# Three chunks of probabilities per row transposed by TensorE instead of DMA, in row tiles 28 to 31

## The chip, the cores and the metric

One Trainium2 chip, one of its cores. The metric is the device time of one execution in microseconds (us), and lower is better. A profiled execution gives a span (first to last instruction) and its own device time.

## What is computed

Two graph layers over 4096 nodes with 512 features. Layer 0 is masked attention; layer 1 multiplies by the raw adjacency matrix.

```python
    h = jnp.maximum(_layernorm(x, axis=-1), 0.0)
    # layer 0
    node_att = jax.nn.softmax(h @ node_w, axis=0)
    g = h @ edge_w
    e = jnp.where(adj > 0, g @ g.T, NEG_BIG)
    edge_att = jax.nn.softmax(e, axis=1)
    x = x + adj * (node_att * edge_att) @ (h @ weight) + bias
    # layer 1
    h = jnp.maximum(_layernorm(x, axis=-1), 0.0)
    x = x + relu((adj @ h) @ weight1)
```

## The kernel before

The 4096 rows are 32 row tiles of 128 (called rows 0 to 31 here), the 4096 columns are 8 chunks of 512. Every engine has a program written out by hand; its order is the order of the code, and semaphores tie the engines together. Nothing is scheduled by a planner.

Every float32 operand of a large product is split into two float16 halves, "hi" (made by ScalarE, ACT) and "lo" (the rest, made by VectorE, DVE), and a product is three TensorE (PE) matmuls: hi*hi, hi*lo, lo*hi.

The attention phase has one step per row on each engine. Scores are symmetric, so for row i only the chunks from i // 4 on are computed; the others were transposed by earlier rows, stored in DRAM, and are loaded (`load_scores`, L430) straight into `probs`, the one row of scores and probabilities in SBUF. For rows 28 to 31 only chunk 7 is computed; chunks 0 to 6 are loaded, and nothing is transposed for later rows any more, so the two PSUM banks `scoresT_ps` (banks 3 and 6) are idle from then on.

For row i, DVE's step is: `make_x1(i-2)` (L1102, which needs all of row i-2's attention product); the masks (L1040, which add a penalty and take the maximum) of chunks 4 to 7, since chunks 0 to 3 were masked in the step before; row maximum; then per chunk c the product with the adjacency (`times_adj`, L1049) and the lo half (`p_lo_of`, L864). Between them stand layer 0's second layernorm (of row i-2), `y_lo_of(i-3)`, and the masks of the next row's chunks 0 to 3. ACT takes the exponentials in four parts (L687: chunk 0, chunk 1, chunks 2 and 3, chunks 4 to 7), and per chunk the hi half (`p_hi_of`, L727), with casts of the adjacency (L681) and `y_hi_of(i-3)` (L738) between. SyncE (SP) then issues for each chunk a DMA transpose of both halves out of a staging slot into `pT` (L448), and the load of the next row's scores into the chunk that has come free (L430); among these stand loads of adjacency halves (L409, 1 MB each), of x (L412), the transpose of h1 (L454) and the store of x1 (L459). A load of chunk c waits until `p_lo_of(i, c)` is done, since both halves are read out of `probs`.

PE's step i is one row ahead with the scores and one behind with the products: `make_scores(i, c)` (12 matmuls of 512 columns a chunk, L1241), then `add_products(i-1, c)` for c = 0 to 7 (12 matmuls a chunk, L1325), with `make_y(i-3)` (12 matmuls, L1241, from h1T) behind c = 2. The code of that loop:

```python
                for c in range((0, PASSED)[i == 1], CHUNKS if i else 0):
                    add_products(i - 1, c)
                    k = c - (0, PASSED)[i == 1]
                    ...
                    if c == 2 and i >= 3:
                        make_y(i - 3)
```

After row 31's step PE does `add_products(31, c)`, with `make_y(29)` behind c = 1 and `make_y(30)` behind c = 7, and then layer 1 (L1375), matmuls back to back to the end of the kernel.

Of the kernel before, what the change touches and what calls it, by code (L numbers as in the profile page):

```python
# [7 lines left out]
P = 128  # L8
N, D = 4096, 512
TILES = N // P  # L10
KD = D // P
CW = 512
CHUNKS = N // CW
# [13 lines left out]
P_SCALE = 256.0  # L27
# [3 lines left out]
SUPER = CW // P  # L31
# [65 lines left out]
def moved_total():  # L97
    return moved(TILES, first_moved(TILES))
# [19 lines left out]
H1_AFTER = 5  # L118


@functools.lru_cache(None)
def stages():

    turns = []
    for i in range(TILES):
        for c in range(CHUNKS):
            turns.append((i, c))
            if c == H1_AFTER and i >= 2:
                turns.append((i - 2, "h1"))
    turns += [(TILES - 2, "h1"), (TILES - 1, "h1")]  # L130
    used, holds, found = {}, {}, {}
    for n, turn in enumerate(turns):
        row = turn[0] if turn[1] != "h1" else min(turn[0] + 2, TILES - 1)
        slots = SLOTS[row // SUPER]
        slot = min(slots, key=lambda k: (used.get(k, -1), slots.index(k)))
        found[turn] = (slot, holds.get(slot))
        used[slot], holds[slot] = n, turn
    return found
# [25 lines left out]
def build_program(nc, x, adj, weight, bias, node_w, edge_w, weight1, out):  # L164
    f32, f16, bf16 = mybir.dt.float32, mybir.dt.float16, mybir.dt.bfloat16
    ALU, ACT, AX = mybir.AluOpType, mybir.ActivationFunctionType, mybir.AxisListType
# [10 lines left out]
    with ExitStack() as ctx:  # L177
# [3 lines left out]
        def sem(name):  # L181
            return ctx.enter_context(nc.semaphore(name))
# [5 lines left out]
        probs = sb("probs", [P, N], f32)  # L188
# [49 lines left out]
        pT = arena[:, 3:5].rearrange("p a n -> p (a n)").bitcast(f16).rearrange(  # L238
            "p (c h b n) -> p c h b n", c=CHUNKS, h=2, b=BPC)
# [38 lines left out]
        scoresT_ps = [banks[:, b, :] for b in (3, 6)]  # L278
# [43 lines left out]
        scoresT_made = sem("scoresT_made")  # L322
# [3 lines left out]
        pT_hi_made = sem("pT_hi_made")  # L326
# [37 lines left out]
        penalty_made = sem("penalty_made")  # L364
        loaded_in = [sem(f"loaded_in{c}") for c in range(CHUNKS - 1)]
        probs_made = sem("probs_made")
        pT_in = [sem(f"pT_in{c}") for c in range(CHUNKS)]
        odd_made = sem("odd_made")

# [3 lines left out]
        def _(sp):  # L373
# [68 lines left out]
            def transpose_probs(i, c):  # L442
                n = i * CHUNKS + c
                sp.wait_ge(pT_lo_made, n + 1)
                if n == 0:
                    sp.wait_ge(s_done, TILES)
                wait_from(sp, att_done, n - CHUNKS + 1)
                sp.dma_start_transpose(pT[:, c].rearrange("p h b n -> p (h b) n"),  # L448
                                       stage[stages()[i, c][0]].rearrange("p h n -> p (h n)")).then_inc(pT_in[c], 16)
# [27 lines left out]
            def step(i):  # L477
                if i >= 2:
                    store_x1(i - 2)
                if 0 < i < EARLY:  # L480
                    store_adj(i, 3)
                for c in range(3 if i in (1, 2) else first_moved(i), CHUNKS - 2):
                    store_scoresT(i, c)
                for c in range(CHUNKS):
                    transpose_probs(i, c)
                    if c == 0 and first_moved(i) < CHUNKS - 1:
                        store_scoresT(i, CHUNKS - 2)
                    if c == (4 if i else 2) and first_moved(i) < CHUNKS:
                        store_scoresT(i, CHUNKS - 1)
                    if c == H1_AFTER and i >= 2:  # L490
                        transpose_h1(i - 2)
                    if i == 0 and 2 <= c < 5:
                        store_scoresT(1, c - 2)
                    if i == 1 and c in (4, 5, 7):
                        store_scoresT(2, (4, 5, 7).index(c))
                    if i + 1 < EARLY and c in (3, 5, 7):
                        store_adj(i + 1, (c - 3) // 2)
                    if i + 1 < TILES and c < (i + 1) // SUPER:
                        load_scores(i + 1, c)
                    if mirrored(i + 1) and c == (i + 1) // SUPER:  # L500
                        load_mirror(i + 1)
                    if c == 2 and 2 * i + 3 < 2 * TILES:
                        load_adj(2 * i + 3)
                    if c == 6 and 2 * i + 4 < 2 * TILES:
                        load_adj(2 * i + 4)
                    if c == 4 and i >= 2:
                        next_x(i - 1)
# [116 lines left out]
        def _(act):  # L624
# [97 lines left out]

            def p_hi_of(i, c):
                n = i * CHUNKS + c
                act.wait_ge(probs_made, n + 1)
                slot = stage_free(i, c)
                nc.scalar.activation(stage[slot][:, 0], probs[:, c * CW:(c + 1) * CW], ACT.Copy,  # L727
                                     scale=P_SCALE).then_inc(pT_hi_made, 1)
# [132 lines left out]
        def _(dve):  # L861
# [189 lines left out]
            def p_lo_of(i, c):  # L1051
                n = i * CHUNKS + c
                dve.wait_ge(pT_hi_made, n + 1)
                to = stage[stages()[i, c][0]]
                lo_of(to[:, 1], probs[:, c * CW:(c + 1) * CW], P_SCALE, to[:, 0], pT_lo_made)

# [177 lines left out]
        def _(pe):  # L1234
# [10 lines left out]
            def transposed(bank, block_of, done, blocks=range(BPC)):  # L1245
                for b in blocks:
                    last = nc.tensor.transpose(bank[:, b * P:(b + 1) * P], block_of(b), ident[:, :])  # L1247
                last.then_inc(done, 1)
# [55 lines left out]
            def transpose_scores(i, c):  # L1304
                m = moved(i, c)
                pe.wait_ge(raw_made, m + 1)
                wait_from(pe, scoresT_made, m - 1)
                transposed(scoresT_ps[m % 2], lambda b: raw[:, b * P:(b + 1) * P], scoresT_done,
                           moved_blocks(i, c))

            def make_y(i):
                pe.wait_ge(h1T_in, (i + 1) * 16)
                wait_from(pe, y_lo_made, i)
                product(y_ps, lambda a, k: h1T[:, a, k, :], lambda b, k: w1_hl[:, b, k, :], y_done)

            def add_products(i, c):
                pe.wait_ge(pT_in[c], (i + 1) * 16)
                if c == 0:
                    wait_from(pe, x1_made, i - 1)
                    if i == 0:  # L1320
                        pe.wait_ge(s_lo_made, TILES)
                for b in range(BPC):
                    j = c * BPC + b
                    for m, (h, s) in enumerate(((0, s_hi), (0, s_lo), (1, s_hi))):
                        last = nc.tensor.matmul(att_ps[i % 2], pT[:, c, h, b, :], s[:, j, :], start=(j == 0 and m == 0),  # L1325
                                                stop=(j == TILES - 1 and m == 2))
                last.then_inc(att_done, 1)

            def step(i):
                R = i // SUPER  # L1330
                for c in range(R, CHUNKS):
                    if i == 0 and c == CHUNKS - 1:
                        pe.wait_ge(g_lo_made, GROUPS * KD)
                    make_scores(i, c)
                    if i == 1 and c == BPC + 2:
                        for k in range(PASSED):
                            add_products(0, k)
                    if i == 1 and c < 2:
                        transpose_scores(0, CHUNKS - 2 + c)
                    if c - 2 >= first_moved(i):  # L1340
                        transpose_scores(i, c - 2)
                    if i == 0 and c % 2:
                        support((GROUPS - 1) * GT + c // 2, 2, c // 2)
                    if i == 0 and c == 0:
                        pe.wait_ge(node_step, 2)
                        nc.tensor.matmul(y_ps[:, 0:P], node_row[:, :], ident[:, :], start=True, stop=True).then_inc(node_row_done, 1)
                    if i == 0 and c == 5:
                        pe.wait_ge(node_exp_made, 1)
                        nc.tensor.matmul(y_ps[:, 0:1], ones[:, :], node_sum[:, :], start=True, stop=True).then_inc(node_total_done, 1)
# [3 lines that stand above are left out]
                    if k == 0 and first_moved(i) < CHUNKS - 1:  # L1353
                        transpose_scores(i, CHUNKS - 2)
                    if k == 3 and first_moved(i) < CHUNKS:
                        transpose_scores(i, CHUNKS - 1)
                    if c == 2 and i >= 3:
                        make_y(i - 3)

# [88 lines left out]
```

## Time and profile before

| | us |
|---|---|
| median of 3 runs | 1801.26 (1801.19 to 1804.86) |
| device time of the profiled execution | 1797.18 |
| its span | 1795.4 |
| PE busy | 1767.3 (98%) |
| DVE busy | 986.6 (55%) |
| ACT busy | 722.7 (40%) |
| DMA queue that carries the data, share of 16 engines | 79.9% |
| rows 28 to 31 in PE's program | from 1207.8 into the span, to 1317 |

A matmul's record lasts 0.38 us, but the next one starts 0.216 us later; where the text counts PE's time it counts from start to start. "xN" is the number of merged instructions. A bracket such as [2.63 <-DMA h1T<-shared] is idle time of the engine just before the row, and what ended it. "SPq" is the time an issue of a DMA holds SP's queue.

### The profile page before, as it was taken

How to read it: one execution, taken by the hardware profiler on the slowest of the kernel's cores; microseconds unless marked ns; L12 is line 12 of the kernel's file. 1: busy time of each engine (PE TensorE's matmuls, PEld its weight loads, DVE VectorE, ACT ScalarE, POOL GpSimd, SP SyncE). 2: the span in 40 equal slices, each digit the busy share in tenths (PEclk: the TensorE clock that was granted, in tenths of full speed). 3: DMA queues.
4: the chain of work that ended last, by engine and by line, in shares of the span. 5: the costliest groups of instructions: out<-in, count | busy, mean ns of one | idle time of the engine just before them, and what ended most of it. 6: DMA issues, size and time to landing. Idle time of an engine off the chain costs nothing.

```text
span 1795.4 us, 23426 instructions
## 1 busy us (share of the span) xinstructions
PE 1767.3 (98%) x8522; PEld 841.3 (47%) x8522; DVE 986.6 (55%) x2106; ACT 722.7 (40%) x1133; POOL 70.7 (4%) x80
## 2 busy tenths in 40 slices
PE   6999999999999999999999999999899999999999
PEld 3444455445544444444444444444344444444444
DVE  7776466566566666766666667776751333330000
ACT  3333555444445554546446454554421222230000
POOL 1000000000000000000000000000000000000000
PEclk9999999999999999999999999999999999999999
DMA  5434299877777789997998999999989999999300
GB/s 199 99 78 111 75 223 223 206 181 187 186 187 186 197 209 214 225 223 194 216 219 198 237 220 221 235 241 223 248 178 270 300 319 319 311 314 223 88 18 24
DMA packets 596316, 360.07 MB, mean 201 GB/s; under 512 B 470768, under 2 KB 535024, under 8 KB 583920
## 3 DMA queue, kind: packets, MB, share of 16 engines
q1 hardware_dynamic: 596208, 358.69, 79.9%
q8 instruction: 60, 0.98, 0.2%
q14 instruction: 48, 0.39, 0.1%
HBM read 161.22 MB, written 82.05 MB: 135 GB/s over the span
## 4 chain that ended last, share of the span: by engine, by line
PE 83%; DVE 6%; issue 4%; ACT 3%; SPq 2%; DMA 2%; POOL 0%; DVEq 0%; ACTq 0%; POOLq 0%
PE banks L1241 29%; PE banks L1325 26%; PE banks L1375 25%; PE banks L1247 3%; ACT probs L687 2%; SPq L448 1%; DMA probs<-scores_scratch 1%; DVE probs L1049 1%; DVE shared L864 1%; DVE probs L1040 1%; DMA x_sb<-in_x 1%; ACT shared L727 0%; DVE shared L1010 0%; DVE scoresT_sb L864 0%; DVE gT_lo L864 0%
## 5 line engine op out<-in xcount | busy, mean ns | idle before, releaser
L1325 PE MATMUL banks<-s_hi,arena 128*128 128x512 f16 x2048 | 627.4, 379 | 0.0
L1325 PE MATMUL banks<-s_lo,arena 128*128 128x512 f16 x1024 | 388.1, 379 | 0.0
L1325 PEld LDWEIGHTS banks<-s_hi,arena 128*128 128x128 f16 x2048 | 200.3, 98 | 233.4 <-issue 0.2
L864 DVE SCALAR_TENSOR_TENSOR shared<-probs,shared 128x512 f16<-128x512 f32 x236 | 163.9, 698 | 92.9 <-ACT shared L727 92.8
L1241 PE MATMUL banks<-gT_hi,gT_lo 128*128 128x512 f16 (+1 forms) x576 | 209.7, 366 | 0.0
L1241 PE MATMUL banks<-gT_lo,gT_hi 128*128 128x512 f16 (+1 forms) x576 | 209.7, 366 | 0.0
L1241 PE MATMUL banks<-gT_hi 128*128 128x512 f16 (+1 forms) x576 | 209.4, 366 | 0.0
L1049 DVE TENSOR_TENSOR probs<-probs,arena 128x512 f32<-128x512 f32 x256 | 175.8, 687 | 42.2 <-ACT probs L687 41.8
L727 ACT ACTIVATE shared<-probs 128x512 f16<-128x512 f32 x236 | 145.4, 628 | 124.8 <-DMA arena<-shared 109.6
L1375 PE MATMUL banks<-gT_hi,arena 128*128 128x512 f16 x512 | 194.0, 379 | 0.0
L1375 PE MATMUL banks<-gT_lo,arena 128*128 128x512 f16 x512 | 194.0, 379 | 0.0
L1375 PE MATMUL banks<-gT_hi,s_hi 128*128 128x512 f16 x512 | 194.0, 379 | 0.0
L1375 PE MATMUL banks<-gT_lo,s_hi 128*128 128x512 f16 x512 | 194.0, 379 | 0.0
L687 ACT ACTIVATE probs<-probs,neg_max 128x512 f32<-128x512 f32 (+2 forms) x128 | 145.7, 1143 | 62.4 <-DVE neg_max L1135 62.4
L1040 DVE CUSTOM_DVE_ANT_0 probs<-banks,shared 128x512 f32<-128x512 f32 (+3 forms) x144 | 93.8, 656 | 111.3 <-PE banks L1241 107.2
L1197 DVE TENSOR_REDUCE odd_half<-s_lo 128x1 f32<-128x2048 uint16 x32 | 73.2, 2286 | 148.4 <-DMA s_lo<-in_adj 148.4
L1325 PEld LDWEIGHTS banks<-s_lo,arena 128*128 128x128 f16 x1024 | 100.2, 98 | 113.2
L695 ACT ACTIVATE shared<-banks 128x512 f32<-128x512 f32 (+2 forms) x130 | 73.3, 564 | 192.3 <-PE banks L1247 156.7
L681 ACT ACTIVATE shared<-arena 128x1024 bf16<-128x1024 f32 x128 | 133.9, 1047 | 25.9 <-DMA adj_scratch<-shared 17.5
L830 ACT ACTIVATE shared<-s_lo 128x2048 bf16<-128x2048 f32 x32 | 61.1, 1911 | 166.9 <-DMA s_lo<-in_adj 166.9
L1205 DVE TENSOR_TENSOR s_lo<-s_lo,probs 128x512 f32<-128x512 f32 x32 | 22.1, 692 | 181.9 <-ACT s_lo L837 169.9
L1241 PE MATMUL banks<-w_hl,h1T 128*128 128x512 f16 x384 | 89.8, 384 | 6.4 <-DMA h1T<-shared 6.3
(99 smaller groups left out, 1660.6 us busy)
## 6 DMA issues: line engine op xcount, KB each, us to landing
arena<-in_adj SPq DMA_DIRECT2D x64, 1024.0 KB, 6.3
s_lo<-in_adj SPq DMA_DIRECT2D x32, 1024.0 KB, 9.6
scores_scratch<-scoresT_sb SPq DMA_DIRECT2D x112, 256.0 KB, 2.7
probs<-scores_scratch SPq DMA_DIRECT2D x112, 256.0 KB, 3.6
adj_scratch<-shared SPq DMA_DIRECT2D x64, 256.0 KB, 5.7
adj_scratch<-shared SPq DMA_DIRECT2D x32, 512.0 KB, 5.0
x_sb<-in_x SPq DMA_DIRECT2D x32, 256.0 KB, 3.4
x_scratch<-x_sb SPq DMA_DIRECT2D x32, 256.0 KB, 5.9
```

What stands on the lines that cost most here:

```text
L681: nc.scalar.activation(adj_16[:, q % 2], ring[n % RING][:, q % 2 * QW:(q % 2 + 1) * QW], ACT.Copy).then_inc(adj_16_made, 1)
L687: nc.scalar.activation(piece, piece, ACT.Exp, bias=neg_max[:, :], scale=1.0 / E_SCALE, accum_out=chunk_sum[:, i % 2, g:g + 1]).then_inc(ex ...
L695: nc.scalar.activation(raw[:, a:CW], score_ps[computed(i, c) % SCORE_BANKS][:, a:CW], ACT.Copy).then_inc(raw_made, 1)
L727: nc.scalar.activation(stage[slot][:, 0], probs[:, c * CW:(c + 1) * CW], ACT.Copy, scale=P_SCALE).then_inc(pT_hi_made, 1)
L830: nc.scalar.activation(late_16[:, n % 2], late_adj[n % 2], ACT.Copy).then_inc(late_16_made, 1)
L864: nc.vector.scalar_tensor_tensor(out=to, in0=src, scalar=scale, in1=hi, op0=ALU.mult, op1=ALU.subtract).then_inc(made, 1)
L1040: nc.vector.tensor_tensor_reduce(piece[:, a:CW], piece if c < R else score_ps[computed(i, c) % SCORE_BANKS][:, a:CW], penalty[:, c // 2 % ...
L1049: nc.vector.tensor_tensor(piece, piece, ring[n % RING][:, c % 4 * CW:(c % 4 + 1) * CW], ALU.mult).then_inc(probs_made, 1)
L1197: nc.vector.tensor_reduce(out=odd_half[:, k:k + 1], in_=late_adj[n % 2].bitcast(mybir.dt.uint16)[:, 0:2 * HALF:2], axis=AX.X, op=ALU.max). ...
L1241: last = nc.tensor.matmul(bank, stationary(a, k), moving(b, k), start=(k == 0 and n == 0), stop=(k == KD - 1 and n == 2))
L1325: last = nc.tensor.matmul(att_ps[i % 2], pT[:, c, h, b, :], s[:, j, :], start=(j == 0 and m == 0), stop=(j == TILES - 1 and m == 2))
L1375: last = nc.tensor.matmul(banks[:, slot * GT + t, :], adjT_grp[slot][t][:, j * P:(j + 1) * P], y[:, place(j), :], start=(j == 0 and m == 0 ...
```

## The change

In rows 28 to 31, chunks 0, 1 and 2 of the probabilities no longer go through staging and a DMA transpose. PE transposes the float32 chunk from `probs` into one of the two `scoresT_ps` banks (four 128 by 128 blocks a chunk), ACT writes the hi half from there into `pT`, DVE the lo half. The transposes of row i's chunk c stand in PE's step i right behind `add_products(i-1, c)`. They wait for the product with the adjacency (`probs_made`) and for the bank. `add_products(i, c)` waits for the lo half instead of a DMA.

```diff
+def by_tensor(i, c):
+    return i >= TILES - SUPER and c < 3
@@ SP, step(i)
                 for c in range(CHUNKS):
-                    transpose_probs(i, c)
+                    if not by_tensor(i, c):
+                        transpose_probs(i, c)
@@ ACT
             def p_hi_of(i, c):
                 n = i * CHUNKS + c
+                if by_tensor(i, c):
+                    k = (i - TILES + SUPER) * 3 + c
+                    act.wait_ge(pT_done, k + 1)
+                    nc.scalar.activation(pT[:, c, 0].rearrange("p b n -> p (b n)"), scoresT_ps[k % 2], ACT.Copy,
+                                         scale=P_SCALE).then_inc(pT_hi_made, 1)
+                    return
@@ DVE
             def p_lo_of(i, c):
                 n = i * CHUNKS + c
                 dve.wait_ge(pT_hi_made, n + 1)
+                if by_tensor(i, c):
+                    lo_of(pT[:, c, 1].rearrange("p b n -> p (b n)"), scoresT_ps[((i - TILES + SUPER) * 3 + c) % 2], P_SCALE,
+                          pT[:, c, 0].rearrange("p b n -> p (b n)"), pT_lo_made)
+                    return
@@ PE
+            def transpose_probs(i, c):
+                k = (i - TILES + SUPER) * 3 + c
+                pe.wait_ge(probs_made, i * CHUNKS + c + 1)
+                if k < 2:
+                    pe.wait_ge(scoresT_made, moved_total())
+                else:
+                    r, b = TILES - SUPER + (k - 2) // 3, (k - 2) % 3
+                    pe.wait_ge(pT_lo_made, r * CHUNKS + b + 1)
+                transposed(scoresT_ps[k % 2], lambda b: probs[:, c * CW + b * P:c * CW + (b + 1) * P], pT_done)
+
             def add_products(i, c):
-                pe.wait_ge(pT_in[c], (i + 1) * 16)
+                if by_tensor(i, c):
+                    pe.wait_ge(pT_lo_made, i * CHUNKS + c + 1)
+                else:
+                    pe.wait_ge(pT_in[c], (i + 1) * 16)
@@ PE, step(i), behind add_products(i - 1, c)
+                    if by_tensor(i, c):
+                        transpose_probs(i, c)
```

PE's program before, in row 28's step: the end of the row's scores (L1241) and the first chunk of row 27's product (L1325, out of `pT` in the arena, times `s_hi` and `s_lo`), which runs on into the second chunk.

```order
L1241 MATMUL banks<-gT_hi,gT_lo 128x512
L1325 MATMUL banks<-s_hi,arena 128x512
L1325 MATMUL banks<-s_lo,arena 128x512
L1325 MATMUL banks<-s_hi,arena 128x512 x2
L1325 MATMUL banks<-s_lo,arena 128x512
L1325 MATMUL banks<-s_hi,arena 128x512 x2
L1325 MATMUL banks<-s_lo,arena 128x512
L1325 MATMUL banks<-s_hi,arena 128x512 x2
L1325 MATMUL banks<-s_lo,arena 128x512
L1325 MATMUL banks<-s_hi,arena 128x512 x2
```

The same place now (lines have moved: L1259 was L1241, L1356 was L1325, L1265 was L1247, the transpose on PE).

```order
L1259 MATMUL banks<-gT_hi,gT_lo 128x512
L1356 MATMUL banks<-s_hi,arena 128x512
L1356 MATMUL banks<-s_lo,arena 128x512
L1356 MATMUL banks<-s_hi,arena 128x512 x2
L1356 MATMUL banks<-s_lo,arena 128x512
L1356 MATMUL banks<-s_hi,arena 128x512 x2
L1356 MATMUL banks<-s_lo,arena 128x512
L1356 MATMUL banks<-s_hi,arena 128x512 x2
L1356 MATMUL banks<-s_lo,arena 128x512
L1356 MATMUL banks<-s_hi,arena 128x512
L1265 MATMUL banks<-ident,probs 128x128 x4
L1356 MATMUL banks<-s_hi,arena 128x512
```

The four transposes of row 28's chunk 0 now stand 12 matmuls behind the row's scores, in front of everything else that PE does in the step.

SP's program before, at the start of row 28's step: it begins behind the store of x1 (L459); L448 is a transpose of probabilities, L430 a load of row 29's scores, L409 a load of an adjacency half.

```order
L459 DMA x_scratch<-x_sb 128x512
L448 DMA_TRANSPOSE arena<-shared 128x8x128
L430 DMA probs<-scores_scratch 128x512
L448 DMA_TRANSPOSE arena<-shared 128x8x128
L430 DMA probs<-scores_scratch 128x512
L448 DMA_TRANSPOSE arena<-shared 128x8x128
L430 DMA probs<-scores_scratch 128x512
L409 DMA arena<-in_adj 128x2048
L448 DMA_TRANSPOSE arena<-shared 128x8x128
L430 DMA probs<-scores_scratch 128x512
```

And now (L466 was L459, L437 was L430, L416 was L409, L455 was L448):

```order
L466 DMA x_scratch<-x_sb 128x512
L437 DMA probs<-scores_scratch 128x512 x3
L416 DMA arena<-in_adj 128x2048
L455 DMA_TRANSPOSE arena<-shared 128x8x128
L437 DMA probs<-scores_scratch 128x512
```

Three transposes are gone from the front of the step; the order of the rest is the same.

## Rows read from the trace of the kernel before

**Rows 1.** Waits of PE, 1100 to 1500 us: us in total, times, longest.

```profile
PE banks L1241 <- DMA h1T<-shared: 6.3, 3, 3.0
```

**Rows 2.** Stretches: length, busy us (count) per engine, PE clock, DMA share, GB/s.

```profile
1209.00:1238.00 29.00, 29.00 (x137) 13.15 (x135) 21.28 (x52) 14.40 (x23) 1.82 (x2) 1.00 0.97 232
...
1296.00:1325.00 29.00, 25.67 (x111) 10.94 (x109) 20.35 (x47) 12.82 (x21) 3.08 (x3) 0.94 0.83 178
```

**Rows 3.** PE's timeline: start, duration, line, operands, count, idle before and its end.

```profile
1207.77 0.38 PE L1241 MATMUL banks<-gT_hi 128*128 128x512 f16 x1
...
1210.36 0.38 PE L1325 MATMUL banks<-s_hi,arena 128*128 128x512 f16 x1
...
1233.67 0.38 PE L1241 MATMUL banks<-gT_hi 128*128 128x512 f16 x1
...
1273.02 2.76 PE L1241 MATMUL banks<-w_hl,h1T 128*128 128x512 f16 x12 [2.63 <-DMA h1T<-shared]
...
1302.05 4.45 PE L1241 MATMUL banks<-w_hl,h1T 128*128 128x512 f16 x12 [2.95 <-DMA h1T<-shared]
...
1325.36 2.76 PE L1241 MATMUL banks<-w_hl,h1T 128*128 128x512 f16 x12 [0.73 <-DMA h1T<-shared]
```

**Rows 4.** DVE's timeline: the first adjacency products of rows 28, 29, 30 and 31.

```profile
1221.04 1.40 DVE L1049 TENSOR_TENSOR probs<-probs,arena 128x512 f32<-128x512 f32 x2 [0.88 <-ACT probs L687]
...
1250.80 1.40 DVE L1049 TENSOR_TENSOR probs<-probs,arena 128x512 f32<-128x512 f32 x2 [0.88 <-ACT probs L687]
...
1279.20 1.40 DVE L1049 TENSOR_TENSOR probs<-probs,arena 128x512 f32<-128x512 f32 x2 [0.88 <-ACT probs L687]
...
1307.92 1.40 DVE L1049 TENSOR_TENSOR probs<-probs,arena 128x512 f32<-128x512 f32 x2 [0.88 <-ACT probs L687]
```

**Rows 5.** PE's timeline around one transposed chunk in row 27's step.

```profile
1196.97 0.60 PE L1247 MATMUL banks<-ident,shared 128*128 128x128 f32 x4
1197.41 0.38 PE L1325 MATMUL banks<-s_hi,arena 128*128 128x512 f16 x1
```

**Rows 6.** DVE's timeline: x1 and last masks of row 29; x1 of row 31.

```profile
1243.80 0.75 DVE L1102 SCALAR_TENSOR_TENSOR x_sb<-banks,row_fac,x_sb 128x512 f32<-128x512 f32 x1 [2.20 <-issue]
...
1246.38 0.42 DVE L1010 TENSOR_SCALAR shared<-shared 128x1024 bf16<-128x1024 bf16 x1
...
1248.22 0.69 DVE L1040 CUSTOM_DVE_ANT_0 probs<-probs,shared 128x512 f32<-128x512 f32 x1 [1.41 <-DMA probs<-scores_scratch]
...
1248.84 0.69 DVE L1040 CUSTOM_DVE_ANT_0 probs<-banks,shared 128x512 f32<-128x512 f32 x1
...
1343.81 0.75 DVE L1102 SCALAR_TENSOR_TENSOR x_sb<-banks,row_fac,x_sb 128x512 f32<-128x512 f32 x1 [9.95 <-PE banks L1325]
```

**Rows 7.** ACT's timeline: row 28's hi halves of chunks 0 to 2; y of row 29.

```profile
1222.75 0.61 ACT L727 ACTIVATE shared<-probs 128x512 f16<-128x512 f32 x1
...
1225.26 0.61 ACT L727 ACTIVATE scoresT_sb<-probs 128x512 f16<-128x512 f32 x1
...
1226.72 0.61 ACT L727 ACTIVATE scoresT_sb<-probs 128x512 f16<-128x512 f32 x1
...
1328.16 0.60 ACT L738 ACTIVATE gT_hi<-banks 128x512 f16<-128x512 f32 x1 [5.72 <-PE banks L1241]
```

**Rows 8.** SP's timeline: row 28's transpose of chunk 4, load of chunk 6.

```profile
1234.00 3.97 SPq L448 DMA_TRANSPOSE arena<-shared  x1
...
1244.29 0.59 SPq L430 DMA_DIRECT2D probs<-scores_scratch  x1
```

**Rows 9.** Stretches of 1 us behind PE's waits of 2.63 and 2.95 us.

```profile
1303.00:1304.00 1.00, 1.00 (x3) 0.30 (x2) 1.00 (x5) 0.00 (x0) 0.00 (x0) 0.50 1.16 262
...
1273.00:1274.00 1.00, 0.98 (x5) 0.51 (x6) 0.86 (x3) 0.00 (x0) 0.00 (x0) 1.00 1.06 256
```

**Rows 10.** PE's timeline at its first work, behind 12.43 us of idle.

```profile
12.43 3.58 PE L1247 MATMUL banks<-ident,arena 128*128 128x128 f32 x16 [12.43 <-DVE arena L899]
15.84 2.31 PE L1241 MATMUL banks<-probs,shared 128*128 128x512 f16 x9
```

More of the change, by code:

```diff
@@ L126, in stages @@
         for c in range(CHUNKS):
-            turns.append((i, c))
+            if not by_tensor(i, c):
+                turns.append((i, c))
             if c == H1_AFTER and i >= 2:
@@ L366, in build_program @@
         probs_made = sem("probs_made")
+        pT_done = sem("pT_done")
         pT_in = [sem(f"pT_in{c}") for c in range(CHUNKS)]
@@ L484, in step @@
                 for c in range(CHUNKS):
-                    transpose_probs(i, c)
+                    if not by_tensor(i, c):
+                        transpose_probs(i, c)
                     if c == 0 and first_moved(i) < CHUNKS - 1:
```

## The prediction, made before the changed kernel ran

> **What bounds the kernel now.** I read the page's busy table first: TensorE (PE) is busy for 98% of the span, so a change is worth what it adds to or takes from PE's program and its waits. The waits of PE come next [rows 1]: from 1100 to 1500 us PE waits three times, 6.3 us in all, each time for h1T in front of make_y. Then the stretches [rows 2]: DMA is 0.97 busy in a row of 29 us, and only towards row 31 does PE fall short of full. The timeline places the waits [rows 3]: 2.63 us in row 30's step, 2.95 in row 31's, 0.73 in front of y(29), which starts at 1325.36. Behind y(29) PE waits for nothing, so I carry the sum up to that start; what it moves by, the end moves by.
>
> The view that decides is how far PE is ahead of the softmax. Let p(i) be the moment at which chunk 0 of row i is multiplied by the adjacency. [Rows 4] show pairs of products of 1.40 us, so one is done 0.70 behind the row's start: p(28) = 1221.7, p(29) = 1251.5, p(30) = 1279.9, p(31) = 1308.6. PE starts row 28's scores at 1207.77 and has them at 1210.36 [rows 3], 12 matmuls in 2.59 us (0.216 each). Until now PE needed nothing of row i in step i.
>
> **What the change removes.** Twelve DMA transposes of 256 KB, off SP and the DMA engines. No PE wait of today is for them, only for h1T, which is behind them in SP's queue. The three waits, 6.3 us, could go. So could the cost of the clock behind the second of them: y(28) takes 4.28 us from start to start (1302.05 to 1306.33) where 2.59 is normal, the granted clock being 0.50, the 1.2 GHz level, from 1303 on [rows 3, 9]: 1.7 us.
>
> **What it adds on PE.** Twelve chunks of four transposes. [Rows 5]: four of the same kind hold PE from 1196.97 to 1197.41, 0.44 us. 12 x 0.44 = 5.3 us. On ACT and DVE the same number of instructions of the same size; reading from PSUM costs no more there (0.60 for y's half against 0.61 [rows 7]).
>
> The rule that bears on this price is in the Trainium skill, "TensorE: Matmul & The Clock Gate", Part 4: PE-mode transpose, which gives about 275 ns for one 128 by 128 transpose inside a kernel. By it a chunk would cost 1.1 us, 0.66 more, some 8 us more over the twelve. The trace agrees with it for one record's length but not for the pitch, which is 0.11 us [rows 5], and the pitch is what PE's queue pays.
>
> **The wait that it adds.** In step i the transposes of chunk 0 stand behind the scores and one chunk of products. PE gets there in row 28 at 1210.36 + 2.59 = 1212.95; the data is there at p(28) = 1221.7. PE stands for **8.7 us** with everything behind it in its queue: seven chunks of row 27's product, y(25) and row 29's scores. Nothing earlier in that softmax depends on PE any more, so p(28) does not move. A stall this long drops the clock: behind 12.43 us of idle PE's first 16 transposes take 3.41 us (12.43 to 15.84), 0.213 each against 0.11 [rows 10, 5], 1.7 us lost, the same as behind 2.95 us. I take 1.7 us for row 28.
>
> From p(i) on, PE's step is fixed: three transposed chunks (1.32), seven chunks of products and y, 96 matmuls (20.72). So row i-1's product is complete at p(i) + 22.04, and then a new loop closes. DVE's make_x1(i-1) stands first in step i+1 and waits for that product: 0.31 us later, as in [rows 6] (PE's last matmul ended at 1343.50 by the pitch, DVE starts at 1343.81). From there to the last mask: 2.9 us to the third mask (1243.80 to 1246.38 for all but the second penalty, and of its 0.42 I count 0.3, as short DVE instructions overlap), 0.62 for the third, so 3.5. From the last mask's start to p: 1248.84 to 1251.5 [rows 6, 4], 2.65. The loop is 22.04 + 0.31 + 3.5 + 2.65 = **28.5 us** a row. Row 30's scores, 2.59 us, are ready well before the last mask needs them, and PE reaches the next transposes 22.04 + 5.18 = 27.2 behind p(i), so it stands another 1.3 us in rows 29, 30 and 31.
>
> **The loads beside this loop.** Today's rows take 29.8, 28.4 and 28.7 us [rows 4], set by the load of chunk 6, issued at 1244.29 [rows 8] and ending DVE's wait at 1248.22 [rows 6]. Two things move it. PE transposes chunk 2 at p + 0.44 + 2.59 + 0.44 + 2.59 to p + 6.5; with 0.20 from PE to ACT (y ended at 1327.96, ACT at 1328.16 [rows 3, 7]) its hi half starts at p + 6.7 instead of p + 5.0 (1226.72), and DVE's half 0.75 later than now (ACT used to have the hi half some 1 us before DVE came to it). In row 28, with the slow clock, the delay is some 2.4. Against it SP is rid of three transposes. They lay in front of the part of the step in which SP is behind (SP is held from chunk 3 on, above all for 3.97 us by chunk 4's transpose [rows 8], behind the 1 MB load), so only the queue's being emptier helps. I take 1 to 2.7 us of gain. The two about cancel or gain: the loads allow 27 to 28.7 us a row, and the loop of 28.5 sets the pace.
>
> **The sum.** p(31) = 1221.7 + 1.7 + 3 x 28.5 = 1308.9, about where it is now. But from p(31) to y(29) PE has the step (22.04), two chunks of row 31's product (5.18): 27.2 us. y(29) starts at 1336.1 instead of 1325.36: **+10.7 us**. In PE's own account: stalls 8.7 + 3 x 1.3 = 12.6, transposes 5.3, clock 1.7 against 1.7, waits -6.3, together 11.6. A wait in the trace is counted from the end of the last matmul, 0.38 behind its start, where the next would have started 0.216 behind it; three waits are thus 0.5 us longer in PE's account, which leaves 11.1, and 0.4 of rounding. h1T(29) is there by 1325 and no longer waited for; y(30) is 15.5 us behind y(29) and moves along. On the median: 1801.26 + 10.7 = **1812.0 us** (the profiled execution, 1797.18, would be 1807.9; the difference of 4.1 between it and the median is carried along).
>
> **Rivals.** (a) *The clock does not fall at the 8.7 us stall*: +9.0, 1810.3. For it: the 2.63 us wait left the clock at 1.00 [rows 9]; against: both longer idles did not. (b) *The loads set the pace.* If chunk 4's transpose is held as long as now, DVE's delay of 0.75 stays in each row and 2.4 in row 28: p(31) = 1308.6 + 3.9 = 1312.5, +14.3, 1815.6. Against: three transposes fewer in a DMA queue that was 0.97 busy. (c) *The clock falls in every row*, at each stall of 1.3 us: three times 1.7 on top, +15.8, 1817. Against: 2.63 us did no harm. The Trainium skill has this as a rule ("TensorE: Matmul & The Clock Gate", HAM oscillation: a TensorE that waits for data between bursts pays for the slow clock again each time); the trace shows it for one of the waits and not for another. (d) *Faster*: the transposes find their data ready, so PE pays 5.3 and is given back 6.3 + 1.7: -2.7, 1798.6. It needs p(28) at or before 1212.95, 8.7 us earlier than it is, or PE that much later; row 29 would be worse, its scores started at 1233.67 and p(29) was 1251.5. It turns on PE's lead over the softmax, which is the surest number here. (e) *About nothing*: the stall comes but the relieved loads give most of it back; only if the loop were below 26 us a row.
>
> **How the numbers follow.** Forecast, +9.5 to +12.5: 0.60. (a) 0.10, (b) 0.15, (c) 0.07, (d) 0.04, (e) 0.04. The forecast, (a) and (b) hold 0.85; with (b)'s end and 1.5 us for the spread of a median of three, the range is 1807 to 1817. A measurement can tell about 0.2%, 3.6 us, from no change: faster 0.04, same 0.04, slower 0.92.
>
> **What would show it.** In the changed kernel's waits PE must have a new entry in front of the transposes: one of 8 to 9 us in row 28 at about 1213, and three of 1 to 2 us, released by DVE's adjacency product. No wait for h1T. The granted clock at 0.50 for some 3 us behind the long stall. DVE's make_x1 in rows 29 to 31 released by PE. Rows 28 to 31 at 28.5 us each. Wrong would be: PE's wait in row 28 under 5 us, a pitch of the transposes above 0.11, or the later stalls growing.

## The result and the profile after

| | before | after |
|---|---|---|
| median of 4 runs, us | 1801.22 (1798.68 to 1804.86) | 1817.33 (1815.68 to 1817.72) |
| ratio | | 1.0086, 95% interval 1.0071 to 1.0102 |
| span of the profiled execution, us | 1795.4 | 1815.4 |
| mean granted clock of TensorE (PE) | 0.999 | 0.995 |

The change makes the kernel slower, by 16.1 us between the medians. The forecast was 10.7 us and 1812.0; the measured median lies 0.3 us above the top of the range. (The median of before is of one run more than in the table ahead of the prediction.)

First the waits of PE, of the changed kernel, 1100 to 1500 us (us in total, times, longest), against [rows 1]:

```profile
PE banks L1265 <- DVE probs L1063: 15.7, 4, 9.8
```

The three waits for h1T are gone, and four waits of the transposes (L1265) for DVE's adjacency product (L1063) stand in their place. PE's timeline shows where, against [rows 3] (start, duration, line, operands, count, idle before and what ended it):

```profile
1210.60 0.38 PE L1259 MATMUL banks<-gT_hi 128*128 128x512 f16 x1
...
1225.78 1.12 PE L1265 MATMUL banks<-ident,probs 128*128 128x128 f32 x4 [9.84 <-DVE probs L1063]
...
1257.27 0.66 PE L1265 MATMUL banks<-ident,probs 128*128 128x128 f32 x4 [1.89 <-DVE probs L1063]
...
1287.25 0.66 PE L1265 MATMUL banks<-ident,probs 128*128 128x128 f32 x4 [2.56 <-DVE probs L1063]
...
1317.74 0.66 PE L1265 MATMUL banks<-ident,probs 128*128 128x128 f32 x4 [1.37 <-DVE probs L1063]
...
1345.01 2.75 PE L1259 MATMUL banks<-w_hl,h1T 128*128 128x512 f16 x12
```

The first row is the start of row 28's scores, the last the start of y(29). The whole span is 20.0 us longer, but 2.8 us of that lie ahead of row 28, where the change does nothing (1210.60 against 1207.77). So I compare the **stretch** from the start of row 28's scores to the start of y(29): 134.4 us now, 117.6 before (1325.36 - 1207.77), 16.8 more.

DVE's timeline of the changed kernel, against [rows 4, 6]: the first adjacency products (L1063) of the four rows, and make_x1 (L1120) and the mask of chunk 6 (L1054) in front of rows 29, 30 and 31.

```profile
1225.03 1.40 DVE L1063 TENSOR_TENSOR probs<-probs,arena 128x512 f32<-128x512 f32 x2 [0.88 <-ACT probs L695]
...
1250.35 0.75 DVE L1120 SCALAR_TENSOR_TENSOR x_sb<-banks,row_fac,x_sb 128x512 f32<-128x512 f32 x1 [3.54 <-PE banks L1356]
...
1253.95 0.69 DVE L1054 CUSTOM_DVE_ANT_0 probs<-probs,shared 128x512 f32<-128x512 f32 x1 [0.72 <-DMA probs<-scores_scratch]
...
1256.52 1.40 DVE L1063 TENSOR_TENSOR probs<-probs,arena 128x512 f32<-128x512 f32 x2 [0.88 <-ACT probs L695]
...
1279.67 0.75 DVE L1120 SCALAR_TENSOR_TENSOR x_sb<-banks,row_fac,x_sb 128x512 f32<-128x512 f32 x1 [3.42 <-PE banks L1356]
...
1283.93 0.69 DVE L1054 CUSTOM_DVE_ANT_0 probs<-probs,shared 128x512 f32<-128x512 f32 x1 [1.39 <-DMA probs<-scores_scratch]
...
1286.51 1.40 DVE L1063 TENSOR_TENSOR probs<-probs,arena 128x512 f32<-128x512 f32 x2 [0.88 <-ACT probs L695]
...
1311.34 0.75 DVE L1120 SCALAR_TENSOR_TENSOR x_sb<-banks,row_fac,x_sb 128x512 f32<-128x512 f32 x1 [3.61 <-PE banks L1356]
...
1314.42 0.69 DVE L1054 CUSTOM_DVE_ANT_0 probs<-probs,shared 128x512 f32<-128x512 f32 x1 [0.20 <-DMA probs<-scores_scratch]
...
1317.00 1.40 DVE L1063 TENSOR_TENSOR probs<-probs,arena 128x512 f32<-128x512 f32 x2 [0.88 <-ACT probs L695]
```

p(i), 0.70 behind each start of L1063, is 1225.7, 1257.2, 1287.2 and 1317.7: the rows take 31.5, 30.0 and 30.5 us. make_x1 is now released by PE, as forecast, but behind it DVE waits once more, for the load of chunk 6: 0.72, 1.39 and 0.20 us.

Why that load is late is in SP's timeline of the changed kernel. The first row below is PE's, the last matmul of chunk 3 of row 28's product and the first of chunk 4; then SP's transposes of row 29's chunks 3, 4 and 5, of h1 and of chunk 6, and the load of chunk 6.

```profile
1268.78 0.59 PE L1356 MATMUL banks<-s_hi,arena 128*128 128x512 f16 x2
```

```profile
1269.24 1.24 SPq L455 DMA_TRANSPOSE arena<-shared  x1
...
1271.84 1.24 SPq L455 DMA_TRANSPOSE arena<-scoresT_sb  x1
...
1274.67 1.25 SPq L455 DMA_TRANSPOSE arena<-scoresT_sb  x1
1276.03 1.79 SPq L461 DMA_TRANSPOSE h1T<-shared  x1
...
1278.54 1.24 SPq L455 DMA_TRANSPOSE arena<-shared  x1
1279.82 0.56 SPq L437 DMA_DIRECT2D probs<-scores_scratch  x1
```

Chunk 3's last matmul starts at 1268.78 and lasts 0.38, to 1269.16; SP issues at 1269.24. DVE's lo half of that chunk was there at 1267.72, 1.5 us earlier. The next issues come 2.6 and 2.8 us apart; PE's pace of one chunk is 2.59 (12 x 0.216), and ahead of the last of them SP also waited for the load of x. From the transpose of chunk 5 on, SP issues one after the other, up to the load of chunk 6. The releaser is the wait `wait_from(sp, att_done, n - CHUNKS + 1)` in SP's `transpose_probs`: the transpose of row i's chunk c may not overwrite `pT` before PE has used row i-1's chunk c. Before the change PE was far enough ahead in these rows for this not to end last, and chunk 4's transpose was held in the queue instead [rows 8]. Now SP's transposes of chunks 3 to 5 are paced by PE.

The clock, in stretches of 1 us behind the stalls of 9.84 and 2.56 us (length, busy per engine, granted clock, DMA share, GB/s), against [rows 9]:

```profile
1227.00:1228.00 1.00, 1.00 (x4) 0.33 (x3) 0.47 (x2) 1.00 (x2) 0.00 (x0) 0.50 0.00 0
...
1289.00:1290.00 1.00, 1.00 (x4) 0.39 (x3) 1.00 (x2) 1.00 (x1) 0.00 (x0) 0.50 0.33 127
```

0.50 is the 1.2 GHz level. PE's first chunk of products behind the long stall took 4.35 us instead of 2.59, and its four transposes 0.91 instead of 0.44: 2.2 us lost; in row 30 the same chunk took 4.27, 1.7 us lost. So the sum in PE's program is 9.8 + 1.9 + 2.6 + 1.4 of stalls, 5.3 of transposes and 2.2 us more of slow clock than before (3.9 against 1.7), less 6.3: 16.9, and the stretch grew by 16.8.

### The profile page after: what moved, and what is told of

Same layout as the page of the kernel before. It is cut to its first block, busy times and chain, and to the rows that moved or that the text cites. A ratio compares the mean times of both kernels' runs of the same rounds, so it can differ in the third digit from the quotient of the medians.

```text
span 1815.4 us, 23498 instructions
## 1 busy us (share of the span) xinstructions
PE 1777.0 (98%) x8570; PEld 849.1 (47%) x8570; DVE 985.7 (54%) x2106; ACT 723.2 (40%) x1133; POOL 70.6 (4%) x80
## 4 chain that ended last, share of the span: by engine, by line
PE 81%; DVE 6%; DMA 4%; issue 4%; ACT 3%; SPq 2%; POOL 0%; DVEq 0%; ACTq 0%; POOLq 0%
PE banks L1259 27%; PE banks L1356 26%; PE banks L1408 24%; PE banks L1265 3%; DMA probs<-scores_scratch 2%; ACT probs L695 1%; DMA arena<-shared 1%; DVE shared L878 1%; SPq L455 1%; DVE probs L1063 1%; DVE probs L1054 1%; DMA x_sb<-in_x 1%; ACT shared L741 0%; DVE shared L1024 0%; SPq L461 0%
## 5 line engine op out<-in xcount | busy, mean ns | idle before, releaser
L1356 PE MATMUL banks<-s_hi,arena 128*128 128x512 f16 x2048 | 631.3, 380 | 0.0
L1356 PE MATMUL banks<-s_lo,arena 128*128 128x512 f16 x1024 | 389.5, 380 | 0.0
L1356 PEld LDWEIGHTS banks<-s_hi,arena 128*128 128x128 f16 x2048 | 201.1, 98 | 234.0 <-issue 3.0
L1259 PE MATMUL banks<-gT_hi 128*128 128x512 f16 (+1 forms) x576 | 210.0, 367 | 1.1 <-DVE chunk_max L1054 1.1
L1259 PE MATMUL banks<-gT_lo,gT_hi 128*128 128x512 f16 (+1 forms) x576 | 210.5, 367 | 0.0
L1259 PE MATMUL banks<-gT_hi,gT_lo 128*128 128x512 f16 (+1 forms) x576 | 210.4, 367 | 0.0
L878 DVE SCALAR_TENSOR_TENSOR shared<-probs,shared 128x512 f16<-128x512 f32 x228 | 157.4, 694 | 90.1 <-ACT shared L741 89.9
L1063 DVE TENSOR_TENSOR probs<-probs,arena 128x512 f32<-128x512 f32 x256 | 175.5, 686 | 43.4 <-ACT probs L695 43.0
L741 ACT ACTIVATE shared<-probs 128x512 f16<-128x512 f32 x228 | 140.6, 628 | 130.4 <-DMA arena<-shared 115.2
L1054 DVE CUSTOM_DVE_ANT_0 probs<-banks,shared 128x512 f32<-128x512 f32 (+3 forms) x144 | 93.8, 656 | 114.4 <-PE banks L1259 110.2
L1356 PEld LDWEIGHTS banks<-s_lo,arena 128*128 128x128 f16 x1024 | 100.5, 98 | 113.0 <-issue 1.3
L851 ACT ACTIVATE s_lo<-banks 128x512 f32<-128x512 f32 x32 | 18.6, 588 | 181.4 <-PE banks L1408 181.4
```

Of the source, the lines that this page charges most:

```text
L878: nc.vector.scalar_tensor_tensor(out=to, in0=src, scalar=scale, in1=hi, op0=ALU.mult, op1=ALU.subtract).then_inc(made, 1)
L1054: nc.vector.tensor_tensor_reduce(piece[:, a:CW], piece if c < R else score_ps[computed(i, c) % SCORE_BANKS][:, a:CW], penalty[:, c // 2 % ...
L1063: nc.vector.tensor_tensor(piece, piece, ring[n % RING][:, c % 4 * CW:(c % 4 + 1) * CW], ALU.mult).then_inc(probs_made, 1)
L1259: last = nc.tensor.matmul(bank, stationary(a, k), moving(b, k), start=(k == 0 and n == 0), stop=(k == KD - 1 and n == 2))
```

## The experiments

Theory A: the cost is the place of the wait. PE loses its lead over the softmax and is left with its work behind p(31). Theory B: the cost is the transposing and the longer way from PE over ACT to DVE. C and D are stated where they are tested. "Stretch" is as above, from each run's one profile; p(28) itself lies 11.1 to 16.2 us behind the start of row 28's scores in these profiles without any change ahead of it, so a stretch is good to some 2 us. Ratios are from the timed runs, each against runs of the kernel before made beside it.

The change also deals the staging slots anew, over the DMA transposes that are left (`stages()`, not in the diff above). The later place and the run without transposes carry that too; no run tests it alone.

**The waits without the transposes.** On the kernel before:

```diff
@@ PE, step(i), behind add_products(i - 1, c)
+                    if i >= TILES - SUPER and c < 3:
+                        pe.wait_ge(probs_made, i * CHUNKS + c + 1)
```

> The kernel before, with nothing but TensorE's three waits for the adjacency products of row i's chunks 0, 1, 2 put where the change has them (behind chunk 0, 1, 2 of row i-1's product, rows 28 to 31); the DMA transposes stay and TensorE transposes nothing. I measure from the start of row 28's scores to the start of y(29): 117.6 us before, 134.4 after the change. Theory A (the cost is the place of the wait: TensorE loses its lead over the softmax, and is left with 25.9 us of work behind p(31)): 126 to 129 us, that is +9 to +11 us on the kernel. Theory B (the cost is the transposing itself, on TensorE and in the longer way from TensorE over ACT to DVE): under 122 us, +0 to +4.

Ratio 1.0066 (1.0049 to 1.0083), +12 us, stretch 128.9. PE's waits from 1200 to 1400 us:

```profile
PE banks L1325 <- DVE probs L1049: 14.7, 4, 7.2
```

Slightly above what A expected, and none of these chunks is transposed on PE here. Three quarters of the change's cost come with its waits alone. The stretch is 3.9 to 5.5 us under those of the change's two profiles (the second is below); the transposes are 5.3.

**The transposes without the waits.** On the kernel before:

```diff
+                    if i >= TILES - SUPER and c < 3:
+                        j = (i - TILES + SUPER) * 3 + c
+                        ...
+                        for b in range(BPC):
+                            last = nc.tensor.transpose(scoresT_ps[j % 2][:, b * P:(b + 1) * P], ident[:, :], ident[:, :])
```

> The kernel before, with 48 transposes of the constant identity put into TensorE's program where the change has its own, without any wait on the softmax; the DMA transposes stay. It does 5.3 us more work on TensorE and nothing else. Theory A: TensorE's waits for h1T shrink by nearly as much, stretch 117.6 to 120 us, kernel +0 to +2. Theory B: 123 us and more, +5 or more.

Ratio 1.0017 (1.0004 to 1.0029), +3 us, between 1 and 5. In its profile PE waits nowhere in these rows and the stretch is 114.0, but p(28) is there only 11.1 us behind the scores; the timed runs count more. 5.3 us of work cost about 3, more than A's 0 to 2 by the middle of the interval and under B's 5.

**Row 31 only.** On the changed kernel (and the counts that go with it):

```diff
-    return i >= TILES - SUPER and c < 3
+    return i == TILES - 1 and c < 3
```

> The change in row 31 only (3 chunks, 12 transposes, 1.3 us of TensorE instead of 5.3). Theory A: TensorE reaches the transposes of row 31 some 15 us before p(31), stands there, and the whole lead is lost at once: stretch 127 to 130 us, +9 to +12 us with the slow clock behind the stall. Theory B (a cost for each row): a quarter of the change's 16.8, stretch 122, +4.

Ratio 1.0068 (1.0052 to 1.0085), +12 us, stretch 129.3, for a quarter of the transposes. PE's timeline at row 31's transposes:

```profile
1307.30 1.11 PE L1265 MATMUL banks<-ident,probs 128*128 128x128 f32 x4 [14.66 <-DVE probs L1063]
```

The stall is 14.7 us, where 15 was expected from the lead that PE has by then. B is out as the main cause: the cost does not go by the number of transposes.

**The same transposes, later in PE's step:**

```diff
-                    if by_tensor(i, c):
-                        transpose_probs(i, c)
                     if c == 2 and i >= 3:
                         make_y(i - 3)
+                    if i >= TILES - SUPER and c == 3:
+                        transpose_probs(i, 0)
+                        transpose_probs(i, 1)
+                    if i >= TILES - SUPER and c == 4:
+                        transpose_probs(i, 2)
```

> The change with the same transposes later in TensorE's step: those of chunks 0 and 1 behind chunk 3 of row i-1's product, that of chunk 2 behind chunk 4, where TensorE by the trace of before arrives 2 us or less ahead of p(i). Theory A: the long stall is gone (waits for the adjacency product under 3 us each), the loads come up to 2 us later a row: stretch 117 to 122 us, -1 to +4. Theory B: as the change, 131 us or more, +14 or more.

Ratio 0.9987 (0.9978 to 0.9997), -2.3 us; stretch 114.6, with no wait of PE from 1200 to 1400 us. Its stretches (columns as in [rows 2]):

```profile
1238.00:1267.00 29.00, 29.00 (x141) 13.90 (x140) 22.77 (x56) 14.33 (x24) 1.81 (x2) 1.00 0.91 220
1267.00:1296.00 29.00, 28.95 (x140) 13.69 (x139) 22.52 (x56) 15.51 (x24) 1.81 (x2) 1.00 0.91 231
```

PE is full, the clock stays at 1.00. The same instructions, moved by three chunks of products and y, turn +16 into -2. The load of chunk 6 of the next row goes out 20.2, 20.4 and 19.8 us behind p(28), p(29) and p(30) here; in the change it was 24.5, 22.6 and 23.8, before 22.6, 21.5 and 22.0. The rows take 27.3, 27.6 and 26.5 us, PE's own 27.2.

**Row 28 only.** On the changed kernel (and the counts that go with it):

```diff
-    return i >= TILES - SUPER and c < 3
+    return i == TILES - SUPER and c < 3
```

> The change in row 28 only. TensorE stands for the same 8 to 10 us, but rows 29 to 31 are as before, and there the kernel before had 6.8 us of waits for h1T and 1.7 us of slow clock that a later TensorE no longer has. Theory A (only the lead that is missing at p(31) costs): from the start of row 28's scores to y(29) 120 to 124 us (117.6 before), +3 to +6 on the kernel. Rival C (a TensorE that is late slows the softmax itself, because SyncE's transposes of chunks 3 to 7 wait until TensorE has used the chunk of the row before): the softmax rows 29 to 31 stay at 30 us and more each, stretch 127 or more, +10.

Ratio 1.0028 (1.0016 to 1.0040), +5 us, stretch 120.9. The stall is there in full (9.06 us), yet the stretch is only 3.3 us longer than before: most of the stall is won back in rows 29 to 31, where PE now waits for nothing. C holds for one row and not for the next two. Behind PE's stall SP's chunk 3 of row 28 goes out 13.3 us behind p(28) (9.8 before), DVE waits 2.23 us for chunk 6's load, and row 29 takes 32.2 us (31.5 in the change). Then, with the later rows' transposes back on DMA, rows 30 and 31 take 29.2 and 28.4 us, and SP's chunk 3 goes out 10.1 and 9.8 us behind p(29) and p(30), nearly as before, unpaced. So C as stated, all three rows slow, is out: it works in the rows in which PE is late.

**The stalls filled with matmuls.** On the changed kernel, behind the wait for the bank:

```diff
-                pe.wait_ge(probs_made, i * CHUNKS + c + 1)
...
+                if c == 0:
+                    for _ in range(36 if k == 0 else 6):
+                        nc.tensor.matmul(scoresT_ps[k % 2], w1_hl[:, 0, 0, 0:P], w1_hl[:, 0, 1, :], start=True, stop=True)
+                pe.wait_ge(probs_made, i * CHUNKS + c + 1)
```

> The change, with TensorE kept busy during part of its stalls: 36 matmuls of 512 columns on constant data (7.8 us) in front of row 28's wait and 6 (1.3 us) in front of those of rows 29 to 31, into the idle bank; their results are not used. If the slow clock behind the stalls is a cost of its own (2.2 us in row 28, 1.7 in row 30 of the profile after the change), the granted clock stays at 1.00 and the kernel gains 2 to 4 us against the change, +12 to +14 against before. If the clock costs nothing, because another wait ends last, it stays at +16.

Ratio 1.0078 (1.0059 to 1.0097), +14 us, at the upper end of what the clock's cost would give. The mean granted clock is 1.000, the longest wait 1.31 us. Its stretch of 130.2 is best held against the second profile of the change (below), whose p(28) lies as far behind the scores (13.5 us): 132.8, so 2.6 us for the clock; in that profile PE lost 1.3 us in row 28 and 1.6 in row 30 to it. By the timed runs alone the two intervals overlap. This run also shows what is left without the clock: rows of 29.6, 29.8 and 30.0 us, where I had forecast 28.5. DVE's make_x1 and mask of chunk 6 in front of its row 30:

```profile
1273.49 0.75 DVE L1120 SCALAR_TENSOR_TENSOR x_sb<-banks,row_fac,x_sb 128x512 f32<-128x512 f32 x1 [3.90 <-PE banks L1359]
...
1277.57 0.69 DVE L1054 CUSTOM_DVE_ANT_0 probs<-probs,shared 128x512 f32<-128x512 f32 x1 [1.20 <-DMA probs<-scores_scratch]
```

The 1.20 us, 0.99 in front of row 29, are the load of chunk 6 again.

**No transposes of these chunks at all** (both halves, ACT's and DVE's, go from `probs` untransposed into `pT`, and PE's transposes are left out; the products get other values). On the changed kernel, ACT's part of it:

```diff
-                    act.wait_ge(pT_done, k + 1)
-                    nc.scalar.activation(pT[:, c, 0].rearrange("p b n -> p (b n)"), scoresT_ps[k % 2], ACT.Copy,
+                    act.wait_ge(probs_made, n + 1)
+                    act.wait_ge(att_done, n - CHUNKS + 1)
+                    nc.scalar.activation(pT[:, c, 0].rearrange("p b n -> p (b n)"), probs[:, c * CW:(c + 1) * CW], ACT.Copy,
```

> The kernel before, without any transpose of chunks 0 to 2 in rows 28 to 31, on DMA or TensorE: the halves are written untransposed from the probabilities into pT, so those products are of other values. It leaves the transposes' work out and shows the most that taking them off SyncE and DMA can be worth. Theory A: the relief is real, TensorE's waits for h1T go and nothing takes their place: stretch 104 to 112 us, -5 to -9 on the kernel. Rival D (the DMA relief is worth nothing, the loads set the pace anyway): 116 us and more, -1 to 0.

Ratio 0.9975 (0.9962 to 0.9989), -4.5 us, between -2 and -7; stretch 108.9 and no wait of PE. The relief of SP and DMA is real, and D is out. The profiled execution (1789.8) was the fastest of ten, so the stretch flatters.

**y in front of the transposes.** On the changed kernel:

```diff
+                    if i >= TILES - SUPER and c == 0:
+                        make_y(i - 3)
                     if by_tensor(i, c):
                         transpose_probs(i, c)
-                    if c == 2 and i >= 3:
+                    if c == 2 and 3 <= i < TILES - SUPER:
                         make_y(i - 3)
```

> The change, with y(i-3) in TensorE's program in front of the transposes instead of behind those of chunk 2, in rows 28 to 31: 2.6 us of work move into the stall, and everything behind the transposes comes 2.6 us earlier against p(i), the chunks for which SyncE's transposes wait included. Theory A with rival C: the stretch shrinks by 2.6 behind p(31) and by 1 to 2.6 a row, 134.4 to 125 to 129 us, +8 to +12 on the kernel. If the rows' pace were set by the loads alone: 131 to 132, +13.

Ratio 1.0037 (1.0025 to 1.0050), +6.7 us, stretch 123.8. Better than either reading: moving 2.6 us of PE's work per row ahead of the wait gave 9 of the 16 us back. PE's waits, 1200 to 1400 us:

```profile
PE banks L1265 <- DVE probs L1063: 3.6, 2, 3.1
PE banks L1259 <- DMA h1T<-shared: 2.2, 1, 2.2
```

Rows 29 to 31 take 29.1, 28.0 and 27.3 us. The 3.1 us are row 28's; with the work gone from behind p(i), the later stalls go but for 0.52 us in row 30.

This run also takes PE's pace off SP in rows 29 and 30. SP's timeline of row 29, the transpose of chunk 3 and the load of chunk 6:

```profile
1263.91 1.24 SPq L455 DMA_TRANSPOSE arena<-shared  x1
...
1274.40 0.56 SPq L437 DMA_DIRECT2D probs<-scores_scratch  x1
```

PE has used chunk 3 of row 28 by 1262.73, DVE's lo half is there at 1263.88, and SP issues behind that, 10.5 us behind p(29) (1253.38) instead of 12.0. The load of chunk 6 goes out 21.0 us behind p(29) and 20.5 behind p(30), where the change had 22.6 and 23.8.

**Fewer chunks, at the later place.** On the changed kernel, chunks 0 and 1 (and the counts that go with it; the transposes behind each chunk are gone):

```diff
-    return i >= TILES - SUPER and c < 3
+    return i >= TILES - SUPER and c < 2
...
+                    if i >= TILES - SUPER and c == 3:
+                        for b in range(2):
+                            transpose_probs(i, b)
```

> Chunks 0 and 1 only, both behind chunk 3 of row i-1's product, rows 28 to 31: 3.5 us of transposes on TensorE instead of 5.3, two transposes a row off SyncE instead of three. If TensorE's program is the bound in these rows once the stall is gone (it waited nowhere in the profile of the version with three chunks), this gains up to 1.8 us on that one: -2 to -5 us against before. If taking SyncE's third transpose away was what kept the waits for h1T at nothing, they return and it is at -2 or worse.

Ratio 0.9999 (0.9987 to 1.0011): no change, less gain than expected. And chunk 0 alone, the same edit with 1 for 2:

> Chunk 0 only, behind chunk 3 of row i-1's product: 1.8 us on TensorE, one transpose a row off SyncE. By the same two readings: -2 to -6 us against before if TensorE's program is the bound, 0 if the waits for h1T are back at 5 us or more.

Ratio 1.0002 (0.9992 to 1.0013). In their profiles PE waits again in these rows, 3.6 us with two chunks, all for the adjacency product, and 7.2 with one (6.0 of it for the adjacency product, 1.2 for h1T), since the softmax's rows take 29 us once more. So PE's work is not the bound with two, and the gain came only with the third chunk taken off SP.

**The change, and the later place, once more:**

> The change itself, once more, beside the others of this call: +14 to +17 us. In its profile SyncE's transpose of chunk 3 must again be issued some 0.2 us behind the end of TensorE's chunk 3 of the row before (theory A with C), and DVE wait for the load of chunk 6 behind make_x1 in at least two of rows 29 to 31.

> The version with the three chunks' transposes behind chunks 3 and 4, once more, to see whether -2.3 us holds: -1 to -4 against before.

The change: 1.0104 (1.0087 to 1.0121), +18.7 us, a little more than expected, stretch 132.8 (from the fastest of its four executions, so it flatters). The later place: 0.9982 (0.9971 to 0.9993), -3.2 us. The version with the later place beats both kernels in both of its comparisons. In the second profile of the change SP's chunk 3 of row 29 goes out at 1264.07, 12.0 us behind p(29) (1252.06), as it does in the first (1269.24 against 1257.22), and 9.8 before; DVE's waits for chunk 6's load behind make_x1 are 1.37, 1.03 and 0.87 us. Its stalls:

```profile
1252.10 0.66 PE L1265 MATMUL banks<-ident,probs 128*128 128x128 f32 x4 [2.54 <-DVE probs L1063]
...
1281.74 1.11 PE L1265 MATMUL banks<-ident,probs 128*128 128x128 f32 x4 [2.20 <-DVE probs L1063]
```

## Why the prediction was right and wrong

- **The stall in row 28**: forecast 8.7 us at 1213, measured 9.84 us from 1216 on and 8.23 from 1213 on in the two profiles. Right, and shown to be the main cause by the waits alone (+12) and by the later place (-2.3 and -3.2).
- **The account from p(31) on**: forecast 27.2 us from p(31) to y(29), measured 27.3 (1317.7 to 1345.01). Right.
- **The price of the transposes**: 0.44 us a chunk at full clock holds (row 28's third chunk: 1234.06 to 1234.50); with one row changed the cost was as high as with the waits alone. The rule in the Trainium skill, "TensorE: Matmul & The Clock Gate", PE-mode transpose, of some 275 ns each, fits the length of one record and again not the pitch: four merged records last 0.60 us [rows 5], three pitches of 0.11 and one length of 0.27.
- **make_x1 closes a loop with PE**: right; make_x1 is released by PE in rows 29 to 31 (DVE's timeline above).
- **"The loads beside this loop"** is the step that failed. I let SP's step run from DVE's lo halves alone, and took from the shorter queue that the loads allow 27 to 28.7 us a row. But SP's transposes of chunks 3 to 7 also wait until PE has used the row before's chunk. The diff does not touch that wait, and in the rows of before it did not end last, so none shows it; it is in the code of `transpose_probs`. Rows 29 to 31 took 31.5, 30.0 and 30.5 us instead of 28.5, and DVE waited 0.72, 1.39 and 0.20 us behind make_x1 for chunk 6's load (1.37, 1.03, 0.87 in the second profile). The wait was not taken away in a run of its own: that needs a second `pT`. What supports it: in the changed kernel SP's transposes of chunks 3 to 5 follow PE's last matmul of that chunk by 0.08 or 0.09 us in eight of nine cases (in the ninth SP was held by the load of x); the same pace is there with the waits alone, where chunk 3 of rows 28 and 29 goes out 12.2 and 12.4 us behind p(28) and p(29); and where PE is on time, at the later place and, in rows 29 and 30, with y first, the load of chunk 6 goes out 19.6 to 21.0 us behind p. There the rows take 26.5 to 28.1 us, so the forecast that the relieved loads allow 27 to 28.7 held without the pace. The delay has a second part that the prediction did name: DVE's lo halves come later because they wait for PE's transposes. In row 29 chunk 3's was there 10.5 us behind p, and SP's issue came at 12.0.
- **The clock**: one drop forecast at 1.7 us, two measured, 2.2 and 1.7 (1.3 and 1.6 in the second profile). Rival (c) gave this 0.07 for all rows; it came in one of three. Filling the stalls was worth 2.6 us against a like profile.
- **The sum**: 85.5 + 1.7 us for rows 29 to 31 against 92.0 measured. Of the 4.8 between them 2.2 are the clock (0.5 and 1.7), 2.3 the loads, and 0.3 is rounding. A further 1.2 us is p(28), which lay 15.1 us behind the scores in this execution instead of 14.0; it lies at 13.5 in the second, so that is no effect of the change.
- **The range** was too narrow at the top by these two, which had each been held for a rival instead of being added: (b) and (c) each took place in part, together. Rival (b), the loads set the pace, came by another way than it was stated: chunk 4's transpose was not held long in the queue (1.24 us in each of rows 28 to 30 of the first profile), it was issued late.
- **Still open**: why the transposes alone cost about 3 us when PE had 6.8 us of waits to hide them in, and why taking all transposes away gains no more in the timed runs than 4.5 us although PE's waits and slow clock in these rows were 8.5 in the profile of before.

## What to carry to other kernels

Before an in-order engine is given work that waits for another engine's latest result, read from the trace how far it runs ahead of that result: the whole lead is lost at the new wait, however short the work is and however few times it is done (14.7 us with row 31 alone). Only what the engine would have waited for later anyway comes back, as with row 28 alone. Put such work where the engine arrives when the data does; here three chunks of products and y made the difference between +16 and -2 us. And an engine that turns from early to late wakes waits on it that never showed in the trace of before, so its semaphores are to be looked up in the code on every queue, edited or not.

## What was not expected of the hardware

The length of a stall does not tell by itself whether the clock falls. Behind 2.63 us [rows 9] and 2.54 us (second profile of the change, row 29) PE went on at full pace; behind 2.56 us (first profile, row 30) and 2.60 us (the waits alone, row 29) the granted clock fell to 0.50; and behind 2.20 us (second profile, row 30) its four transposes took 1.11 instead of 0.66, and the granted clock was 0.50 in the stretch behind:

```profile
1282.00:1283.00 1.00, 1.00 (x5) 0.73 (x5) 0.99 (x2) 0.90 (x3) 0.00 (x0) 0.50 0.97 314
```
